# The last expert of the last block of a mixture-of-experts stage, worked in two halves with its second products in other banks, and the last rows stored in two transfers

## What was changed

The eighth expert of the fourth block is worked in columns 0 to 255 and 256 to 511 (two tiles each): ScalarE does Silu and the high part in two instructions each, VectorE the product and the remainder in two each, and TensorE waits for the first half ahead of its first two tiles and for the second half ahead of the other two. These down products go to up_bank[0], which the seventh expert's up products used, and not to down_bank. VectorE's additions of the seventh expert stand behind the eighth's remainders, as before. The 512 rows of the last block are stored in two transfers of two tiles each, each issued when its additions are done.

```diff
--- before.py
+++ after.py
@@ -1295,6 +1295,11 @@
         PASSES = ((0, 0), (0, 1), (1, 0))
         front_tile = {e: e for e in range(BT)}
         NORM_AT = BT
+        HALVES = (slice(0, BW // 2), slice(BW // 2, BW))
+
+        def down_bank_of(b, e):
+
+            return up_bank[0] if (b, e) == (NB - 1, E - 1) else down_bank
 
         with nc.Block() as block:
 
@@ -1309,10 +1314,14 @@
                     sp.dma_start(stage[i], k[f"wi_{n}"].rearrange("e (k p) m -> k p e m", p=P)[kd]).then_inc(wi_in[i], 16)
                 sp.dma_start(wg[:, :, :], k["w_gate"].rearrange("(k p) e -> p k e", p=P)).then_inc(dma["wg_in"], 16)
                 rows = k["out"].rearrange("a (t p) d -> p (a t) d", p=P)
-                for b in range(NB):
+                for b in range(NB - 1):
                     sp.wait_ge(down_read, b * (BT * E) + (BT + BT * E))
                     sp.dma_start(rows[:, bass.ds(b * BT, BT), :], xs[:, bass.ds(b * BT, BT), :]).then_inc(dma["out_ok"], 16)
-                sp.wait_ge(dma["out_ok"], 16 * NB)
+                for half in range(2):
+                    sp.wait_ge(down_read, NB * BT * E + BT // 2 * (half + 1))
+                    at = slice(NT - BT + BT // 2 * half, NT - BT + BT // 2 * (half + 1))
+                    sp.dma_start(rows[:, at, :], xs[:, at, :]).then_inc(dma["out_ok"], 16)
+                sp.wait_ge(dma["out_ok"], 16 * (NB + 1))
 
             @block.gpsimd
             def _(pool):
@@ -1401,6 +1410,17 @@
                     act.wait_ge(down_mm, b * (BT * E) + BT * (e + 1))
                     act.activation(inner_hi[:, e % 2, :], inner[:, e % 2, :], ACT.Copy).then_inc(inh_ok, 1)
 
+                def last_high():
+
+                    act.wait_ge(up_mm, NB * E)
+                    act.wait_ge(inl_ok, NB * E)
+                    for at in HALVES:
+                        act.activation(silu[:, 1, at], up_bank[1][0][:, at], ACT.Silu).then_inc(silu_ok, 1)
+                    act.wait_ge(down_mm, NB * BT * E)
+                    for half, at in enumerate(HALVES):
+                        act.wait_ge(inner_ok, NB * E + 2 + half)
+                        act.activation(inner_hi[:, 1, at], inner[:, 1, at], ACT.Copy).then_inc(inh_ok, 1)
+
                 def turn(b, last):
                     f = b + 1
                     for e in range(E):
@@ -1409,7 +1429,9 @@
                         if e == E - 2 and not last:
                             act.wait_ge(up_mm, b * E + E)
                             normed_high(f)
-                        if e < E - 1:
+                        if last and e == E - 2:
+                            last_high()
+                        elif e < E - 1:
                             expert_silu(b, e + 1)
                             if e == NORM_AT and not last:
                                 normalise(f)
@@ -1534,9 +1556,22 @@
                     for t in range(BT):
                         tile = xs[:, bass.ds(b * BT + t, 1), :].rearrange("p a d -> p (a d)")
                         dve.wait_ge(down_mm, b * (BT * E) + (2 * BT + BT * e + t // 2 * 2 + 2))
-                        dve.scalar_tensor_tensor(out=tile, in0=down_bank[t // 2][:, (t % 2) * D:(t % 2) * D + D],
+                        of = down_bank_of(b, e)
+                        if of is not down_bank:
+                            dve.wait_ge(down_read, (b * E + e) * BT + t + 1)
+                        dve.scalar_tensor_tensor(out=tile, in0=of[t // 2][:, (t % 2) * D:(t % 2) * D + D],
                                                  scalar=route[:, t, e:e + 1], in1=tile, op0=ALU.mult,
                                                  op1=ALU.add).then_inc(down_read, 1)
+
+                def last_low():
+                    for half, at in enumerate(HALVES):
+                        dve.wait_ge(silu_ok, NB * E + half)
+                        dve.tensor_tensor(out=inner[:, 1, at], in0=silu[:, 1, at], in1=up_bank[1][1][:, at],
+                                          op=ALU.mult).then_inc(inner_ok, 1)
+                    for half, at in enumerate(HALVES):
+                        dve.wait_ge(inh_ok, NB * E + half)
+                        dve.tensor_tensor(out=inner_lo[:, 1, at], in0=inner[:, 1, at], in1=inner_hi[:, 1, at].bitcast(F32),
+                                          op=ALU.subtract).then_inc(inl_ok, 1)
 
                 def turn(b, last):
                     f = b + 1
@@ -1547,7 +1582,9 @@
                             normalise(f)
                         if e == E - 2 and not last:
                             normed_low(f)
-                        if e < E - 1:
+                        if last and e == E - 2:
+                            last_low()
+                        elif e < E - 1:
                             expert_inner(b, e + 1)
                             expert_low(b, e + 1)
                         elif not last:
@@ -1673,12 +1710,17 @@
 
                 def down(b, e):
 
-                    pe.wait_ge(inh_ok, b * E + (e + 1))
-                    pe.wait_ge(inl_ok, b * E + (2 + e + 1))
+                    own_bank = down_bank_of(b, e) is not down_bank
+                    if not own_bank:
+                        pe.wait_ge(inh_ok, b * E + (e + 1))
+                        pe.wait_ge(inl_ok, b * E + (2 + e + 1))
                     for t in range(BT):
-                        if t % 2 == 0:
+                        if own_bank and t % 2 == 0:
+                            pe.wait_ge(inh_ok, NB * E + t // 2)
+                            pe.wait_ge(inl_ok, NB * E + 2 + t // 2)
+                        elif t % 2 == 0:
                             pe.wait_ge(down_read, b * (BT * E) + (BT * e + t + 2))
-                        to = down_bank[t // 2][:, (t % 2) * D:(t % 2) * D + D]
+                        to = down_bank_of(b, e)[t // 2][:, (t % 2) * D:(t % 2) * D + D]
                         for a, w in PASSES:
                             last = pe.matmul(to, (inner_hi, inner_lo)[a][:, e % 2, t * P:t * P + P], (wo_hi, wo_lo)[w][:, e, :],
                                              start=(a == w), stop=(a == 1))
```

## The program it belongs to

```python
def reference(x, ...):
    # adaLN: mod = silu(c) @ wmod, six vectors of 256 (sa, ca, ga, sb, cb, gb)
    h = _layernorm(x, axis=-1) * (1 + ca) + sa
    x = x + ga * attention(h)            # 2048 rows, 16 heads, low-rank q and kv, causal softmax
    h = _layernorm(x, axis=-1) * (1 + cb) + sb
    x = x + gb * ffn(h)
    return x

def ffn(x):                              # E, K, M = 8, 2, 128 ; D = 256 ; 2048 rows
    logits = x @ w_gate
    top_logits, top_idx = top_k(logits, 2)
    weights = softmax(top_logits)
    ...
    inter = silu(h0) * h1                # h0 = x @ wi_0[e], h1 = x @ wi_1[e]
    out = inter @ wo[e]                  # summed over the row's two experts by weights
```

## The kernel as it stood

| | us |
|---|---|
| median of 3 runs | 1178.39 |
| lowest and highest | 1176.42, 1179.44 |
| time of the profiled execution | 1178.33 |
| its span in the trace | 1176.4 |
| TensorE busy in it | 1114.3 (95%) |
| VectorE busy | 818.9 (70%) |
| ScalarE busy | 791.4 (67%) |
| GpSimd busy | 699.2 (59%) |

### One profiled run, no edit

The page is one execution under the profiler, slowest core; times in us unless marked ns, Lnnn a source line. Parts: engine busy times, 40 slices in busy tenths (PEclk is TensorE's granted clock), DMA queues, the critical chain, the costliest instruction groups (busy, mean ns, idle before and its releaser), DMA issues. The chain is left out here.

```text
span 1176.4 us, 27725 instructions
## 1 busy us (share of the span) xinstructions
PE 1114.3 (95%) x11356; PEld 930.9 (79%) x11356; DVE 818.9 (70%) x1825; ACT 791.4 (67%) x1104; POOL 699.2 (59%) x579
## 2 busy tenths in 40 slices
PE   5769999999999999999999999999999788999997
PEld 4747788888888888888888888888887687989886
DVE  3778767676767777676767778677676566675776
ACT  3737777877778787778778787877877543333232
POOL 1436776877777677877676776868777662130000
PEclk9889999999999999999999999999999989999999
DMA  9430100010002000100100020010000050000000
GB/s 241 111 116 17 32 20 9 12 48 20 20 2 65 2 20 26 41 20 2 54 12 20 1 65 15 6 48 20 19 2 2 15 166 1 1 19 1 19 18 18
DMA packets 58126, 39.60 MB, mean 34 GB/s; under 512 B 8113, under 2 KB 57329, under 8 KB 57841
## 3 DMA queue, kind: packets, MB, share of 16 engines
q1 hardware_dynamic: 56608, 33.81, 10.3%
q10 hardware_dynamic: 1392, 4.03, 1.3%
HBM read 33.37 MB, written 4.46 MB: 32 GB/s over the span
## 5 line engine op out<-in xcount | busy, mean ns | idle before, releaser
L912 POOL TENSOR_TENSOR pt_lo<-pt 128x1024 f16<-128x1024 f32 x192 | 370.4, 1940 | 182.1 <-ACT pt L969 181.8
L1031 DVE TENSOR_REDUCE gates<-bank 128x1 f32<-128x512 f32 x384 | 261.6, 689 | 147.8 <-PE bank L1113 144.9
L960 ACT ACTIVATE pair<-shift 128x1024 f32<-128x1024 f32 x256 | 263.5, 1029 | 12.5 <-ACT pt L973 0.7
L969 ACT ACTIVATE pt<-pair 128x1024 f32<-128x1024 f32 x192 | 196.0, 1021 | 110.0 <-PE pair L1141 109.3
L1156 PEld LDWEIGHTS bank<-values,pt 128*128 128x128 bf16 x2176 | 196.8, 98 | 80.4 <-issue 52.5
L1156 PE MATMUL bank<-values,pt 128*128 128x65 f16 x2176 | 235.2, 195 | 6.2 <-DVE lat L1057 5.5
L1158 PE MATMUL bank<-values,pt 128*128 128x64 f16 x2176 | 231.8, 192 | 0.0
L1160 PE MATMUL bank<-values,pt_lo 128*128 128x65 f16 x2176 | 230.8, 194 | 0.0
L918 POOL TENSOR_TENSOR pt_lo<-pt 128x512 f16<-128x512 f32 (+3 forms) x256 | 178.3, 723 | 46.4 <-ACT pt L973 46.3
L1158 PEld LDWEIGHTS bank<-values,pt 128*128 128x128 bf16 x2176 | 202.0, 98 | 0.0
L1160 PEld LDWEIGHTS bank<-values,pt_lo 128*128 128x128 f16 x2176 | 201.3, 97 | 0.0
(11 more groups left out here) (222 smaller groups left out, 2291.4 us busy)
## 6 DMA issues: line engine op xcount, KB each, us to landing
turn_by<-rope_cos_by_feature SPq DMA_DIRECT2D x64, 128.0 KB, 3.0
turn_by<-rope_sin_by_feature SPq DMA_DIRECT2D x64, 128.0 KB, 3.0
xs<-in_L_attn_x SPq DMA_DIRECT2D x4, 512.0 KB, 12.1
lat<-in_L_attn_w_o SPq DMA_DIRECT2D x1, 2048.0 KB, 9.5
xs_again<-in_L_attn_x SPq DMA_DIRECT2D x1, 2048.0 KB, 7.9
out<-xs_again SPq DMA_DIRECT2D x4, 512.0 KB, 2.8
lat<-in_L_attn_w_qb ACTq DMA_DIRECT2D x1, 1152.0 KB, 12.4
wq_parts<-wq_hi SPq DMA_DIRECT2D x1, 1152.0 KB, 7.3
```

The lines of the kernel that those rows point to most:

```text
L912: pool.tensor_tensor(out=pt_lo[at][:, :, :].rearrange("p a n -> p (a n)"), in0=full, in1=cut(full), op=ALU.subtract).then_inc(low_ok, 1)
L960: act.activation(s_pair[u % 2][:, :, :], shift_of(item, 1).to_broadcast([P, 2, BW]), ACT.Copy).then_inc(seeded["a"], 1)
L969: act.activation(pt[at][:, :, :], s_pair[u % 2][:, :, :], ACT.Exp).then_inc(exp_done, 1)
L1031: dve.tensor_reduce(out=to, in_=of, axis=AXX, op=ALU.max).then_inc(work_seen["v"], 1)
```

## Forecast, written ahead of the run

The prediction took one serial chain at the kernel's end as the bound, with VectorE the limit after the change. Additions 2.0 us earlier plus 0.5 us from the store made 2.5 us, giving 1175.9 us, range 1174.0 to 1178.0.

## Timing with the edit

Run time stayed within half a per cent, down by 0.29%.

| | before | changed |
|---|---|---|
| median, 20 runs each, us | 1176.92 | 1174.07 |
| lowest and highest | 1175.08, 1180.42 | 1171.24, 1176.24 |
| ratio to before, 95% interval | | 0.9971 (0.9963 to 0.9979) |

The change makes the kernel faster by 0.29%, with an interval of 0.21% to 0.37%: 2.5 to 4.4 us, most likely 3.4; the medians differ by 2.85 us.

A forecast was written before the change was run, and what follows sets the result against it.

The forecast's parts named there:

- The serial chain at the end as what bounds it: Kernel end: the last expert passes ScalarE, VectorE, ScalarE, VectorE in turn from 1165.74 to 1168.36 us, alone bounding the kernel.
- the early start of the last products: TensorE's last twelve products would start at about 1167.5 us instead of 1169.38, their banks being free.
- The length of a half piece on ScalarE: Last expert's halves: estimated 0.43 us each on ScalarE, between half a Silu (0.31) and another 128x256 activation (0.59).
- VectorE as the limit, with eight additions behind its last remainder: Kernel end: eight additions of 0.41 us follow the last remainder at 1167.95, so VectorE ends at 1171.2 us.
- the 2.0 us: Forecast gain at the end of VectorE's last additions: 1171.2 us instead of 1173.20.
- Whether the products run at the upper or the lower level: Last twelve products: claimed that TensorE's clock level leaves VectorE's end at 1171.2 us unchanged.
- The store: Last store: the last half moves half the bytes behind an almost finished earlier half, 0.4 to 0.7 us less.
- The way to the other side: Kernel end: halves cost as much as wholes, two 2.8 us landings follow one another, 1179.6 us; chance of slower 0.03.
- The sum and what was made of it: Whole kernel: 2.0 + 0.5 = 2.5 us, 0.2%; chances: over 0.3% faster 0.19, within 0.3% 0.78, slower 0.03.

## Review

### Why the prediction was wrong: the right chain, terms too small, and a real gain read as no visible change

The main cause: the tail of the kernel became 2.90 us shorter in the traces, and three things carry it: TensorE ran its last twelve products at the upper clock instead of the lower (1.17 us), the waits ahead of and between the last products and additions became shorter (1.01 us), and the last store moved half the bytes (0.72 us). Counted from the start of the last Silu, the last addition ended at 7.46 us before and at 5.28 after, and from there to the end of the span it was 3.20 us before and 2.48 after.

1. **TensorE's clock, 1.17 us, more than half of the 2.18 us that the additions gained.** In the kernel before, TensorE stood idle for 2.26 us ahead of its last twelve products and ran them at a granted clock of 0.50, in 2.92 us. In the same kernel with eight products that nobody reads put into that idle, the twelve started at the same 3.64 us, ran at 1.00, and the last addition ended at 6.29 us. The price of the lower clock is thus measured, but why the clock was low is only in part. It was at 1.00 behind idles of 0.57 us (the change), 1.47 us (other banks alone) and 1.69 us (halves alone), and 0.50 behind 2.26 us in both traces that have that idle. Yet at the kernel's end, behind the last product, it held for at least 3.1 us of idle in the six other traces, and for 4.5 us in the changed kernel with a single store. Had it held as long in the kernel before, the twelve products would have run at the upper level in part or in whole. So the length of the idle does not decide alone, each kernel has one trace, and an execution of the kernel before may lose anything from nothing to 1.17 us. That it does lose in many is suggested by the runs: without the clock 1.73 us of gain would be left, and their interval begins at 2.5. The share is also that of the clock taken first: in the changed kernel, where VectorE covers much of it, the lower level would cost less, as the fourth point below works out.
2. **The shorter waits, 1.01 us.** With the clock at the upper level in each, the end of the additions went from 6.29 to 5.85 us by the other banks alone (0.44 us), to 5.72 by the halves alone (0.57 us), and to 5.28 by both, the sum of the two. Each is read from one trace.
3. **The store, 0.72 us.** A last transfer of 256 KB landed 2.1 us after its issue, one of 512 KB after 2.8. With the two stores alone the kernel before ended 0.77 us sooner behind its last addition, and with the single store put back the changed kernel ended 0.79 us later in all.

Now the prediction, step by step.

- **The serial chain at the end as what bounds it, and the early start of the last products:** right. They were forecast to start about 1.76 us after the last Silu, and started at 1.95. The first remainder was ready at 1.82, the second at 2.14 where 2.21 was forecast.
- **The length of a half piece on ScalarE:** it was put at 0.43 us, between half a Silu and a 128x256 normalisation of 0.59 us. Two half Silus passed in 0.66 us and two half copies in 0.72, so one goes by in 0.33 to 0.36. The normalisation was a bad neighbour to measure by: in the code its scale and bias are operands in memory, and the Silu has neither. The Trainium skill, "ScalarE: Activation LUTs", section "What ACT_TABLE_LOAD costs", gives 0.833 ns an element plus 186 ns for an activation with immediate scale and bias, 93 ns more for each operand read by a pointer, and an overlap of 93 ns between neighbours. The trace agrees for single instructions: the first half Silu took 0.39 us (0.40 by that rule) and the normalisation with two such operands 0.59 (0.585); the pair of half Silus, 0.71 by it, passed in 0.66.
- **VectorE as the limit, with eight additions behind its last remainder:** right, and a little too dear: 3.3 us after the remainder were forecast, and they ended 3.14 us behind it, since they go by at 0.40 and the first starts 0.08 us before the remainder has ended. Together with the 0.07 us at the remainder this is why the 2.0 us fell short of 2.18 (the rest is rounding).
- **"Whether the products run at the upper or the lower level":** this step failed. It took the last products to be hidden behind the additions at either level. With those products made twice, 3.10 us long in place of 1.67, the last addition ended 0.68 us later, because the last two additions wait for the very last product and take 0.88 us. By the same sum, twelve products at the lower level (2.92 us) would end the additions at 1.95 + 2.92 + 0.02 + 0.88 = 5.77 us, 0.49 later than measured. That is an estimate, as no run had the changed kernel at the lower level. (By the forecast's own start of 1.76 us it would be 1.76 + 2.92 + 0.88 = 5.56 against its 5.46, so the sum was safe by its own numbers to 0.1 us.) It was luck that the forecast did not pay for the slip: the clock stayed up. It saw the clock of 0.50 and gave no term to what the shorter idle might do to it, and so put down to waits and halves alone what was in the traces 1.17 us of clock.
- **The store:** 0.5 us in the sum, from a guess of 0.4 to 0.7; it was 0.72. Half the bytes saved the whole difference of 0.7 us in landing, and nothing was lost to the earlier half. With the two stores alone and with the single store put back it measured 0.77 and 0.79. The Trainium skill, "DMA: Bandwidth & Descriptors", section "Anatomy of one DMA — SWDGE (gpsimd) path", fits a transfer by a fixed 2.0 us plus its bytes at 436 GB/s, on another issuing path than this one. The slope agrees roughly (0.6 us for 256 KB against 0.7), the fixed part does not: 2.1 less 0.7 leaves 1.4 us here.
- **The way to the other side:** it had a half piece at the price of a whole one and two landings one behind the other. Neither happened: a half Silu went by at 0.33 us against 0.60 for the whole, and the second store landed 2.1 us after its issue. Its terms, 1171.6 us, two landings of 2.8 and the 1.9 us by which the time exceeds the span, add up to 1179.1, half a microsecond under the 1179.6 that it gave.
- **The sum and what was made of it:** this is where the forecast failed. Its sum of 2.5 us was too small: the tail gained 2.90, of which 0.18 were missing at the additions and 0.22 at the store, and the runs say 3.4. The sum was then read as "probably within 0.3%", with a chance of 0.78, and a visible gain got 0.19. The measured fall is 0.29%, just inside that bound, but its interval from 0.21% to 0.37% is clear of zero and reaches past the bound: the change is a real gain, and to hold it most likely too small to count was the weak step. The forecast of 1175.9 us also started from a median of three runs, 1178.39, that lay 1.5 us above the median of twenty, 1176.92; 2.5 us off the latter would have been 1174.4, and 1174.07 was measured.

What stays open: the ratio of the runs says 3.4 us (2.5 to 4.4) and the traces say 2.90, which is inside the interval. For the halves alone the two agree less well, 0.4 us in the runs (-1.3 to 2.1) and 1.7 in the trace; whether the clock was low in some of those runs is not known. And the four traced kernels with halves began the last Silu at 1163.65 to 1164.24 us, the four without at 1164.99 to 1167.11, though the work ahead is the same. That may be chance, as the twelve runs of the halves alone had a median 1.7 us above its traced one, but no run settles it.

### What to carry to other kernels

At the tail of a kernel, ask for each engine that waits there not only when it starts again but at what rate: here the lower clock cost 1.17 us in the traced execution, and the waits that the edit took away 1.01. Trace the same kernel more than once before calling an idle safe or unsafe for the clock. When the work before the change varies by 3.5 us from one execution to the next, measure from the last event that both kernels share; eight traces read so gave terms that add up, while in whole times the kernel with two stores, 0.77 us shorter at its end, had come out longer than the kernel before. For the last store, split it so that only the newest rows are left: half the bytes came back 0.7 us sooner.

### What the runs showed of the hardware that was not expected

The granted clock follows TensorE's idle late, and not by its length alone. It was 0.50 after an idle of 2.26 us in both traces with that idle, where it had fallen 2.2 to 2.3 us after the product before; in the six others it held for at least 3.1 us behind the last product, in one for 4.5. In the kernel before it was back at 1.00 from 1172.80 to 1174.00, where TensorE did nothing, just after it had been 0.50 while the engine ran its last products without a pause. So an idle of some 2 us can halve TensorE's rate behind it or leave it as it is, and one trace does not say which is usual.

The half pieces were cheap: two of 128x256 on VectorE took 0.75 us where one of 128x512 took 0.69, and on ScalarE 0.66 us against 0.60 for Silu, so that cutting this chain in two cost less than 0.1 us on each engine and step.
